# Two attention layers in one pass: PSUM banks shared out as two for value products and two for projections

### What is the reference?

```python
# layer 0
xn, fn = layernorm(x, gamma_x, beta_x), layernorm(xf, gamma_f, beta_f)
q, k, v = xn @ Wq, fn @ Wk, fn @ Wv                 # each split into 16 heads
w = softmax(einsum('bthd,bnhd->btnh', q, k) * scale, axis=2)
x1 = x + einsum('btnh,bnhd->bthd', w, v).reshape(B, T, D)
# layer 1
Q, K, V = x1 @ Wq.T + bq, xf @ Wk.T + bk, xf @ Wv.T + bv
context = softmax(Q K^T / sqrt(32)) V
out = layernorm(context @ W_o.T + b_o + x1) * ln_gamma + ln_beta
```

### What does the change do?

The value products take two PSUM banks in turn, by the parity of the unit, and wait for the normalising of the unit two before. The misc items take turns in two banks in place of three, so each waits for the low part of the item two before it. The total of PSUM banks stays eight: four for scores, two and two for the rest. In the setup, the four banks for the context's values are the same four, by other names.

```diff
-    BANKS = 3
+    BANKS = 2
...
-        heads_out = ctx.enter_context(nc.psum_tensor("heads_out", [P, 512], F32))
+        heads_out = ctx.enter_context(nc.psum_tensor("heads_out", [P, 2, 512], F32))
         misc = ctx.enter_context(nc.psum_tensor("misc", [P, BANKS, 512], F32))
...
         def value_bank(b):
-            return (misc[:, 0, :], misc[:, 1, :], misc[:, 2, :], heads_out[:])[b]
+            return (misc[:, 0, :], misc[:, 1, :], heads_out[:, 0, :], heads_out[:, 1, :])[b]
...
             def weigh_values(layer, b, u):
                 n = unit(layer, b, u)
-                if not is_int(n, 1):
-                    pe.wait_ge(s_norm, n - 1)
+                if not is_int(n, 2):
+                    pe.wait_ge(s_norm, n - 2)
                 if u == 0:
                     pe.wait_ge(s_v[layer], (b // PER_BATCH) * 16 + 16)
-                half, y = u % 2, heads_out
+                half, y = u % 2, heads_out[:, u % 2, :]
...
-            y = heads_out[:, 0:8 * VW].rearrange("p (h v) -> p h v", v=VW)
+            def heads_of(u):
+
+                return heads_out[:, u % 2, 0:8 * VW].rearrange("p (h v) -> p h v", v=VW)
...
-                dve.reciprocal(rden[:, u % 2, :], y[:, :, HD]).then_inc(s_rden, 1)
+                dve.reciprocal(rden[:, u % 2, :], heads_of(u)[:, :, HD]).then_inc(s_rden, 1)
...
-                dve.tensor_tensor(to.rearrange("p (h d) -> p h d", d=HD), y[:, :, 0:HD],
+                dve.tensor_tensor(to.rearrange("p (h d) -> p h d", d=HD), heads_of(u)[:, :, 0:HD],
```

### What did one profiled run look like?

The page is one execution under the profiler, slowest core; times in us unless marked ns, Lnnn a source line. Parts: engine busy times, 40 slices in busy tenths (PEclk is TensorE's granted clock), DMA queues, the critical chain, the costliest instruction groups (busy, mean ns, idle before and its releaser), DMA issues.

```text
span 1153.3 us, 29559 instructions
## 1 busy us (share of the span) xinstructions
PE 1022.4 (89%) x10256; PEld 808.7 (70%) x10256; DVE 902.1 (78%) x1860; ACT 633.3 (55%) x991; POOL 722.8 (63%) x977
## 2 busy tenths in 40 slices
PE   5974989999889998999889998999889999998875
PEld 4763767777677776777767776777677777776664
DVE  5855678888778887888878887888868888888675
ACT  3434456556555655556556555566555656565542
POOL 4204354776747685776757685776748586767754
PEclk9976999999999999999999999999989999999997
DMA  7536476685758676585857677585767686665533
GB/s 265 188 106 149 104 148 129 119 165 109 172 83 158 123 164 128 114 164 108 168 91 157 121 165 133 112 160 106 176 83 159 122 163 140 118 130 101 109 82 83
DMA packets 394417, 154.95 MB, mean 134 GB/s; under 512 B 362733, under 2 KB 363245, under 8 KB 394273
## 3 DMA queue, kind: packets, MB, share of 16 engines
q1 hardware_dynamic: 394273, 153.02, 64.6%
HBM read 29.69 MB, written 21.32 MB: 44 GB/s over the span
## 4 chain that ended last, share of the span: by engine, by line
PE 63%; DVE 12%; issue 8%; DMA 6%; ACT 5%; POOL 3%; SPq 3%; DVEq 0%; ACTq 0%; POOLq 0%
PE misc L678 31%; PE misc L789 14%; PE heads_out L829 8%; PE scores L811 6%; DMA probT<-part 5%; PE misc L775 3%; DVE prob L1160 3%; DVE top L1152 2%; DVE xT L1132 1%; DMA xin<-xnew 1%; ACT xT L935 1%; DVE zc L1122 1%; DVE stat L1137 1%; ACT prob L953 1%; DVE cT L1132 1%
## 5 line engine op out<-in xcount | busy, mean ns | idle before, releaser
L596 POOL TENSOR_TENSOR part<-prob,part 128x616 f16<-128x616 f32 x256 | 337.1, 1317 | 324.4 <-ACT prob L953 317.2
L678 PE MATMUL misc<-xT,w_q 128*128 128x512 f32 x1536 | 405.7, 411 | 4.8 <-DVE xT L1132 4.8
L678 PEld LDWEIGHTS misc<-xT,w_q 128*128 128x128 f32 x1536 | 283.0, 192 | 75.3 <-DVE xT L1132 5.6
L952 ACT ACTIVATE part<-prob 128x616 f16<-128x616 f32 x256 | 182.8, 714 | 203.7 <-DVE prob L1160 148.4
L829 PEld LDWEIGHTS heads_out<-v_now,probT 128*128 128x128 f16 x3840 | 158.6, 99 | 120.0 <-issue 67.9
L829 PE MATMUL heads_out<-v_now,probT 128*128 128x66 f16 (+1 forms) x3840 | 188.3, 202 | 58.3 <-DMA probT<-part 27.6
L789 PE MATMUL misc<-w_o,cT 128*128 128x512 f32 x768 | 210.4, 415 | 20.7 <-DVE xT L1132 11.0
L1160 DVE TENSOR_TENSOR prob<-scores,top 128x616 f32<-128x616 f32 x256 | 203.6, 795 | 11.2 <-POOL part L596 3.4
L1152 DVE TENSOR_REDUCE top<-scores 128x8 f32<-128x616 f32 x256 | 202.2, 790 | 12.0 <-issue 11.5
L933 ACT ACTIVATE q_all<-misc,cols 128x512 f16<-128x512 f32 x128 | 88.0, 687 | 208.8 <-PE misc L678 208.8
L953 ACT ACTIVATE prob<-prob 128x616 f32<-128x616 f32 x256 | 180.1, 704 | 0.0
(11 more groups left out here) (89 smaller groups left out, 915.9 us busy)
## 6 DMA issues: line engine op xcount, KB each, us to landing
xnew<-x SPq DMA_DIRECT2D x64, 256.0 KB, 3.0
xin<-xnew SPq DMA_DIRECT2D x64, 256.0 KB, 2.6
result<-zc SPq DMA_DIRECT2D x64, 256.0 KB, 3.1
probT<-part SPq DMA_TRANSPOSE x512, 2.7
value_images<-v_now SPq DMA_DIRECT2D x2, 1584.0 KB, 7.9
v_now<-value_images SPq DMA_DIRECT2D x8, 396.0 KB, 3.7
x<-w_turned SPq DMA_DIRECT2D x3, 1024.0 KB, 6.4
k_now<-k_all SPq DMA_DIRECT2D x32, 38.5 KB, 2.2
```

Source lines behind the costliest of these rows:

```text
L596: pool.tensor_tensor(by_heads(parts[LO][u % 2][:, 0:UK]), by_rows(prob[u % 2]), by_heads(parts[HI][u % 2][:, 0:UK]), ALU.subtract).then_in ...
L678: mm = pe.matmul(dst, w[a][:, k, g * P:(g + 1) * P], act[b][:, k, :], start=(n == 0), stop=(n == 3 * KC - 1))
L952: act.activation(by_heads(parts[HI][u % 2][:, 0:UK]), by_rows(p), ACT.Exp).then_inc(s_phigh, 1)
```

### How fast was the old version?

| | |
|---|---|
| median of 3 runs | 1153.14 us (1151.5 to 1154.19) |
| the profiled execution | 1155.06 us, span 1153.3 us |
| TensorE (PE) matmuls busy | 1022.4 us, 89% |
| VectorE (DVE) busy | 902.1 us, 78% |
| GpSimd (POOL) busy | 722.8 us, 63% |
| ScalarE (ACT) busy | 633.3 us, 55% |
| mean granted TensorE clock | 0.964 |
| chain of waits, by engine | PE 63%, DVE 12%, issue 8%, DMA 6%, ACT 5% |

### What did the forecast say?

The prediction took TensorE to set the time in the projection steps. From 1153 us it added 58 us of new waits, took off 11 us for the second value bank and 2 us absorbed in gaps: 1198 us, range 1178 to 1215.

### Did it help?

Slower: a run takes 5.9% more time than it did.

The changed kernel takes 1223.84 us (median of 4 runs, 1219.96 to 1226.17) against 1152.6 us for the kernel before (four runs by then): a ratio of 1.0594, 95% interval 1.0566 to 1.0623. It is slower, as forecast, but by 71 us where 45 were forecast, and above the range.

A forecast was written before the change was run, and what follows sets the result against it.

The forecast's parts named there:

- TensorE bounds the kernel, and each wait for a bank adds to the time: Projection steps: TensorE sets the time, busy 89% of the span with almost no gap; VectorE, at 78%, drains just in time.
- The new waits: Projection starts with two banks: 0.5 us each at qb2, wo1, qb0, 1.3 at wo2, 0.8 at wo3; 58 us in 16 rounds.
- the sum: Whole kernel: 1153 + 58 for new waits - 11 for the value bank - 2 absorbed = 1198 us.
- The second value bank: Mostly transpose steps: removes value products' 21.7 us wait for normalising, but TensorE meets wo0's wait sooner; 11 us gained.
- The 2 us counted as absorbed in gaps: Projection bank waits: 2 us of the new waits were taken to vanish in existing gaps.
- The prediction's strongest case for a faster kernel: VectorE runs early enough that bank waits fall into slack and all 21.7 us are won: 1132 us; chance of faster 0.05.

### Why was the prediction right in direction and too small in size?

The main cause of the 71 us is the third projection bank that was taken away. With that alone removed, and the value products left in one bank, the kernel took 1227.6 us beside 1155.0 us for the kernel before, and the change as a whole took 1223.84 beside 1152.6. The largest single piece lies where the wo2 projection must wait for the drain of the cT3 transposes. With that one wait put back to its old place, by giving the cT3 transposes the idle eighth bank, the kernel with one value bank fell by 29.3 us, to 1198.3.

Below, the growth of a step is the time it takes more than in the kernel before, as a mean over 12 rounds; steps are named by their transposes and projections.

Point by point:

- **TensorE bounds the kernel, and each wait for a bank adds to the time: right.** The span grew by 67.2 us and VectorE's busy time by only 2.2 us.
- **The new waits, forecast at 3.6 us a round: nearly right.** The forecast was 0.5 us each at qb2, wo1 and qb0, 1.3 at wo2 and 0.8 at wo3. The steps with qb0 and wo1 grew by 0.60 each and wo3's by 0.52. The wait at wo2, seen alone when its gap was filled with other matmuls, costs 1.2 us. The step with qb2 grew by 0.55 us in seven of the 12 rounds, as forecast. In the other five TensorE already idled for 2.4 to 3.1 us ahead of it, and the new wait was lost in that: the step grew by about nothing in three, and in two it was 1.5 and 1.4 us shorter, since a low clock fell on it only, or for longer, in the kernel before. The mean is 0.08. The step with zT1 and cT3 grew by 0.17. Together 0.60 + 0.60 + 0.08 + 0.17 + 1.2 + 0.52 = 3.2 us a round. The forecast took 16 rounds of it; the growth at wo2 is there in 13 (rounds 2 to 14).
- **The step that failed: the sum took each wait for its length and the work behind it for its old duration.** The wait at wo2 leaves TensorE empty for 2.05 us, and behind it the granted clock is 0.50, the 1.2 GHz level: in one round six matmuls take 2.93 us where six take 1.64 us a little later. The clock fell there in 9 of the 12 rounds and cost about 1.6 us each time (growth 2.77 us for 1.2), 14 us in the 12 rounds. When six other matmuls filled the gap, the clock stayed at 1.00, the six took 1.65 us, and the kernel took 18.4 us less (medians of four runs each; 8.8 us between the two profiled executions). The Trainium skill, TensorE: Matmul & The Clock Gate, A second HAM failure mode: psum-queue depth-cycling, tells of a kernel whose matmuls go from PSUM bank to PSUM bank and which idles briefly between its groups of matmuls, so often that the clock moves between its two levels. The trace agrees, with 0.50 behind the bank wait and 1.00 after it.

In the kernel before, the gap at wo2 was 0.85 us and the clock never fell behind it. But the price could be read at another place of its trace. In five of the 12 rounds TensorE idled for 2.41 to 3.08 us ahead of the scores of the step with qb2, and each time the clock fell there. One of them, in the timeline and in the table by stretch (length, busy time of PE, PEld, DVE, ACT and POOL, clock, DMA share, GB/s):

```profile
585.97 0.60 PE L811 MATMUL scores<-k_now,q_all 64*128 64x154 f16 x12 [2.85 <-DVE prob L1160]
586.49 2.93 PE L678 MATMUL misc<-xT,w_q 128*128 128x512 f32 x6
```

```profile
586.50:589.40 2.90, 2.90 (x9) 2.21 (x8) 1.92 (x5) 1.99 (x3) 1.32 (x1) 0.50 0.48 75
```

The forecast made the gap at wo2 0.85 + 1.3 = 2.15 us long, near to these, and had no term and no room in its range for the clock.

- **The second value bank, forecast to win 11 us: mis-sized.** Without it value products waited 23.6 us for VectorE, with it not at all, but the transposes' waits grow from 9.0 to 24.5 us. Steps show it most plainly: with it the step of xT2 is 0.86 us a round shorter and the next step, cT0 and xT3, 0.78 longer. Its worth is 0.2 us a round. In the medians (ratios to the kernel before 1.0594 with it, 1.0637 without, intervals overlapping) it is some 5 us and can't be told from nothing. The forecast had the mechanism, that an earlier TensorE meets the next wait for VectorE sooner, but gave away only half of the gain to it. In this stretch VectorE sets the pace, so a buffer on TensorE's side only moves the wait. The wait it moved to was in the same change: xT3, which with two projection banks stands behind the drain of xT2.
- **The 2 us counted as absorbed in gaps** are within what the steps vary by.

In sum: forecast 2.8 us a round (3.6 less 0.8 won or absorbed), measured 4.05. The new waits came 0.4 lower, the clock added 1.2 us a round, and the transpose steps won 0.2 (0.21 at xT0 and xT1, -0.93 at xT2, 0.79 at cT0 and xT3, -0.30 at wo0) and the others 0.1 in place of 0.8. The rest of the difference lies outside these 12 rounds: 18.6 us for the first and last rounds, where four times 2.8 was forecast. That part I did not take apart.

The prediction's strongest case for a faster kernel, 1132 us, was that VectorE would run early enough for the new waits to fall into slack. It fell because VectorE did not come earlier to the projection drains. In one wo2 step of the changed kernel it works through the maximum, the drain of zT1, the subtraction and the reciprocal, from 564.41 to 566.55, before it takes cT3, and TensorE had run out of work at 565.18.

One more trial bears on where the waits come from. When VectorE drained the wo projections ahead of the subtraction, the waits at qb0 and wo3 went (growth 0.60 to 0.00 and 0.52 to 0.10), but the kernel took 1234.1 us, 10 us more than the changed kernel. ScalarE's wait for the subtraction rose from 154.8 to 218.5 us, yet TensorE's idle time was nearly the same: of 16.6 us more in span, 15.4 are TensorE's own busy time, with the mean clock at 0.933 for 0.951. The drain's late place in the order is the cause of those two waits, and moving it cost more in clock than the waits were worth.

### What carries over to other kernels?

Before a bank is moved from one ring to another, list for each item which earlier drain its start will wait for under the new count, and read the time between them from the trace: this gave the waits here to within half a microsecond a round. Then look at how long the bottleneck engine will stand empty at the longest of them, search the trace you have for a gap of that length and the clock behind it, and add the work behind the new gap at the lower clock as a risk of its own. A bank that only helps a stretch set by the draining engine should be counted as winning nearly nothing until the next wait in that stretch has been looked at.

### What did the runs show of the hardware that was not expected?

Behind a gap of 2.05 us without a matmul the granted clock fell to 0.50 in 9 of the 12 rounds, and in the other three the same gap (2.05 to 2.08 us) left the clock at full. Gaps of 0.68 us and 0.47 us at the same place, in the runs with the old wait and with the filled gap, were never followed by the lower clock. The length of one gap does not settle it alone: a gap of 1.57 us ahead of the xT3 transposes was never followed by the lower clock in the changed kernel, but it was in several rounds when VectorE drained the wo projections first. Work that is of no use, 1.65 us of it in an otherwise empty wait, kept the clock at 1.00 there and made the kernel 18.4 us faster.
